# Conversion slices of 128 rows by 2816 numbers and larger descriptors in a fused attention and expert layer on eight cores

### What does this kernel compute?

```python
x = x + attention(layernorm(x))      # 16 heads, 8 chunks, scores scaled per key by lam
y = layernorm(x)
w = softmax(y @ gate_w.T) * top2_mask
h = silu(y @ gate_e.T) * (y @ up_e.T)             # 8 experts, 1408 wide
out = sum_e w_e * (h_e @ down_e.T)
out = out + sigmoid(y @ shared_gate.T) * shared(y) # shared expert, 2816 wide
return x + out
```

### What does the change do?

Each of the 70 conversion transfers now takes a slice of 128 rows by 2816 numbers, where it took 16 whole rows of 22528 (gate and up) or 64 rows of 5632 (down). The bytes of a transfer and of all of them are the same. They are issued at other places: 26 in the attention (four in each of chunks 0 to 5 and two in chunk 6), 28 in half 0 (seven per group, c = 1 to 7, where there were nine, c = 2 to 10), and 16 in half 1 (eight in each of groups 1 and 2). The loads of the shared expert's and expert 0's weights get `max_dma_last_dim=8192`.

```diff
-                    r = (e + 1) * 128 + (16 * q if q < 8 else 64 * (q - 8))
+                    r = (e + 1) * 128
                     if q < 8:
-                        pool.dma_start(d_gub[r - 128:r - 112, :], d_egu[r:r + 16, :]).then_inc(
-                            cv[e + 1], 16)
+                        c = 2816 * q
+                        pool.dma_start(d_gub[r - 128:r, c:c + 2816],
+                                       d_egu[r:r + 128, c:c + 2816]).then_inc(cv[e + 1], 16)
                     else:
-                        pool.dma_start(d_dnb[r - 128:r - 64, :], d_edn[r:r + 64, 0:5632]).then_inc(
-                            cv[e + 1], 16)
+                        c = 2816 * (q - 8)
+                        pool.dma_start(d_dnb[r - 128:r, c:c + 2816],
+                                       d_edn[r:r + 128, c:c + 2816]).then_inc(cv[e + 1], 16)
...
-                            if n >= 0 and i < 1:
+                            if 0 <= n and i < (2 if n < 6 else 1):
                                 to_bf16(1)
...
-                    pool.dma_start(bf(A0, 8192), d_sgu[:, 0:8192]).then_inc(sa_in[0], 16)
+                    pool.dma_start(bf(A0, 8192), d_sgu[:, 0:8192], max_dma_last_dim=8192).then_inc(sa_in[0], 16)
...
             for g in range(4):
-                for c in range(2, 11):
+                for c in range(1, 8):
                     filled(pool, "gu", 0, g, c, 1)
                     to_bf16(1)
...
             for g in range(4):
-                if g > 0:
-                    for c in range(1, 10):
+                if g in (1, 2):
+                    for c in range(1, 9):
                         filled(pool, "gu", 1, g, c, 1)
                         to_bf16(1)
```

More of the change, by code:

```diff
@@ L713, in _ @@
                         pool.wait_ge(x2_st[i], 16)
-                    pool.dma_start(bf(A0, 8192), d_sgu[:, 0:8192]).then_inc(sa_in[0], 16)
+                    pool.dma_start(bf(A0, 8192), d_sgu[:, 0:8192], max_dma_last_dim=8192).then_inc(sa_in[0], 16)
                     filled(pool, "v", 7, 3)
-                    pool.dma_start(bf(A0 + 4 * S_UP, 8192), d_sgu[:, 8192:16384]).then_inc(
+                    pool.dma_start(bf(A0 + 4 * S_UP, 8192), d_sgu[:, 8192:16384], max_dma_last_dim=8192).then_inc(
                         sa_in[1], 16)
-                    pool.dma_start(bf(A0 + 8 * S_UP, 6144), d_sgu[:, 16384:22528]).then_inc(
+                    pool.dma_start(bf(A0 + 8 * S_UP, 6144), d_sgu[:, 16384:22528], max_dma_last_dim=8192).then_inc(
                         sa_in[2], 16)
-                    pool.dma_start(bf(A0 + S_DN, 10240), d_sdn[:, 0:10240]).then_inc(
+                    pool.dma_start(bf(A0 + S_DN, 10240), d_sdn[:, 0:10240], max_dma_last_dim=8192).then_inc(
                         sa_in[3], 16)
@@ L724, in _ @@
             pool.wait_ge(ln2_done, NT)
-            pool.dma_start(bf(A0 + S_DN + 20480, 1024), d_sdn[:, 10240:11264]).then_inc(
+            pool.dma_start(bf(A0 + S_DN + 20480, 1024), d_sdn[:, 10240:11264], max_dma_last_dim=8192).then_inc(
                 sa_in[4], 16)
-            pool.dma_start(bf(B0, 10240), d_sgu[:, 22528:32768]).then_inc(sb_in[0], 16)
+            pool.dma_start(bf(B0, 10240), d_sgu[:, 22528:32768], max_dma_last_dim=8192).then_inc(sb_in[0], 16)
             def shared_out(h, t):
@@ L748, in _ @@
             pool.wait_ge(rt_done, NT)
-            pool.dma_start(bf(B0 + 5 * S_UP, 12288), d_sgu[:, 32768:45056]).then_inc(sb_in[1], 16)
+            pool.dma_start(bf(B0 + 5 * S_UP, 12288), d_sgu[:, 32768:45056], max_dma_last_dim=8192).then_inc(sb_in[1], 16)
             for i in range(2, 4):
                 pool.wait_ge(y_st[0][i], 16 * 4)
-            pool.dma_start(bf(B0 + S_DN, 11264), d_sdn[:, 11264:22528]).then_inc(sb_in[2], 16)
+            pool.dma_start(bf(B0 + S_DN, 11264), d_sdn[:, 11264:22528], max_dma_last_dim=8192).then_inc(sb_in[2], 16)
             filled(pool, "gu", 0, 3, 10, 1)
@@ L755, in _ @@
                 lo, n = PIECE[j]
-                pool.dma_start(bf(A0 + 2 * lo, n), d_egu[0:128, lo:lo + n]).then_inc(e0_in[j], 16)
+                pool.dma_start(bf(A0 + 2 * lo, n), d_egu[0:128, lo:lo + n],
+                               max_dma_last_dim=8192).then_inc(e0_in[j], 16)
             filled(pool, "d", 0, 3, 3, 1)
@@ L759, in _ @@
                 pool.dma_start(bf(A0 + S_DN + 11264 * o, 5632),
-                               d_edn[0:128, 5632 * o:5632 * o + 5632]).then_inc(e0_in[3 + o], 16)
+                               d_edn[0:128, 5632 * o:5632 * o + 5632],
+                               max_dma_last_dim=8192).then_inc(e0_in[3 + o], 16)
             for g in range(4):
-                if g > 0:
-                    for c in range(1, 10):
+                if g in (1, 2):
+                    for c in range(1, 9):
                         filled(pool, "gu", 1, g, c, 1)
```

### Where does the old version spend its time?

How to read it: one execution, slowest core, us unless ns; L and a number is a source line. 1 busy time by engine, 2 the same in 40 slices (tenths; PEclk the granted TensorE clock), 3 DMA queues, 4 the chain that set the end, 5 groups by cost and what they waited for, 6 DMA issues and landing times.

```text
span 1734.6 us, 28793 instructions; the slowest of 8 cores (1680.1 to 1734.6 us)
## 1 busy us (share of the span) xinstructions
PE 1426.9 (82%) x8310; PEld 741.0 (43%) x8457; DVE 607.9 (35%) x1324; ACT 479.8 (28%) x924; POOL 613.6 (35%) x572
## 2 busy tenths in 40 slices
PE   6899999863779595919999748898998988999995
PEld 4566566521234242404454314444444444444442
DVE  3355555341869484711342201121211121112111
ACT  2355555640112120202112012222222222222221
POOL 4465555310011010100111023555555554555552
PEclk9999999976899897959999968999999999999998
DMA  9754543699899999999999974857566665754222
GB/s 190 147 78 106 119 85 71 118 188 223 126 150 124 147 122 144 106 163 165 152 107 126 117 117 159 229 110 187 108 179 115 177 151 142 172 135 97 27 37 37
DMA packets 67980, 227.82 MB, mean 131 GB/s; under 512 B 36734, under 2 KB 36990, under 8 KB 59264
## 3 DMA queue, kind: packets, MB, share of 16 engines
q0 software_dynamic: 58048, 191.25, 65.8%
q1 hardware_dynamic: 9792, 34.72, 6.6%
HBM read 585.74 MB, written 100.27 MB: 395 GB/s over the span
## 4 chain that ended last, share of the span: by engine, by line
PE 49%; DMA 21%; DVE 11%; another core or an unknown queue 7%; issue 5%; DVEq 4%; ACT 2%; POOL 1%; ACTq 0%; SPq 0%; POOLq 0%
PE pb L251 47%; DVE arena L1243 7%; DMA arena<-out 5%; DMA arena<-gub,arena 5%; DMA xn2d<-arena 3%; DMA arena<-sgu 3%; DMA arena<-wk 2%; DVEq L1242 2%; DMA arena<-edn,arena 1%; DVE arena L1469 1%; DVEq L1081 1%; ACT arena L1009 1%; PE pb L562 1%; PE pb L332 1%
## 5 line engine op out<-in xcount | busy, mean ns | idle before, releaser
L251 PE MATMUL pb<-arena 128*128 (+7 forms) x7185 | 1371.8, 348 | 222.7 <-DVE arena L1469 110.7
L251 PEld LDWEIGHTS pb<-arena 128*128 128x128 bf16 (+3 forms) x7332 | 669.3, 101 | 865.6 <-issue 314.7
L1486 DVE TENSOR_TENSOR arena<-pb,arena 128x256 bf16<-128x256 f32 x234 | 91.2, 401 | 593.8 <-ACT arena L1009 573.6
L1243 DVE SCALAR_TENSOR_TENSOR arena<-arena 128x1024 bf16<-128x1024 f32 x144 | 176.5, 1225 | 107.2 <-DMA arena<-out 95.8
L1009 ACT ACTIVATE arena<-pb 128x256 bf16<-128x256 f32 x234 | 82.0, 365 | 342.8 <-PE pb L251 184.9
L784 POOL DMA_INDIRECT arena<-gub,arena x114 | 114.6, 1005 | 148.6 <-PE pb L251 115.9
L982 ACT ACTIVATE arena<-pb 128x512 bf16<-128x512 f32 x88 | 52.6, 597 | 382.8 <-PE pb L251 246.4
L793 POOL DMA_INDIRECT arena<-edn,arena x114 | 113.1, 992 | 91.4 <-PE pb L251 68.3
L878 ACT ACTIVATE arena<-pb,arena 128x256 bf16<-128x256 f32 x256 | 123.8, 567 | 60.3 <-PE pb L251 53.3
L691 POOL DMA_DIRECT2D gub<-egu x56 | 29.8, 532 | 254.6 <-PE pb L251 228.4
L1469 DVE TENSOR_TENSOR arena<-pb,arena 128x512 bf16<-128x512 f32 x88 | 60.5, 689 | 164.9 <-PE pb L251 164.6
(11 more groups left out here) (146 smaller groups left out, 588.2 us busy)
## 6 DMA issues: line engine op xcount, KB each, us to landing
gub<-egu POOLq DMA_DIRECT2D x56, 704.0 KB, 29.8
out<-arena POOLq DMA_DIRECT2D x32, 512.0 KB, 41.5
dnb<-edn POOLq DMA_DIRECT2D x14, 704.0 KB, 38.7
arena<-x SPq DMA_DIRECT2D x16, 512.0 KB, 10.9
out<-arena SPq DMA_DIRECT2D x16, 512.0 KB, 10.8
arena<-out SPq DMA_DIRECT2D x16, 512.0 KB, 27.0
xn2d<-arena SPq DMA_DIRECT2D x16, 256.0 KB, 12.0
arena<-sgu POOLq DMA_DIRECT2D x2, 2048.0 KB, 21.1
```

The costliest lines, as they stand in the source:

```text
L251: return pe.matmul(o, a, b, start=first, stop=last, skip_group_check=True)
L1243: i = dve.scalar_tensor_tensor(bf(JUNK, C), f32(TP[t % 4], C), 1.0, f32(GWB + 4096 * ((e + 1) % 9), C), ALU.mult, ALU.mult, accum_out=lg[: ...
L1486: dve.tensor_tensor(bf(HR[t % 2] + 512 * g, n), PB[bank][:, n:2 * n], bf(SGR[q % 2], n), ALU.mult).then_inc(sig, 1)
```

### How long did it take before?

| what | value |
|---|---|
| three runs, median (lowest to highest) | 1745.91 us (1727.6 to 1812.32) |
| profiled execution, its own time | 1736.15 us |
| its span (slowest of 8 cores; all: 1680.1 to 1734.6) | 1734.6 us |
| TensorE matmul busy | 1426.9 us (82%) |
| VectorE, ScalarE, GpSimd busy | 607.9, 479.8, 613.6 us |
| software DMA queue (issued by GpSimd) | 58048 packets, 191.25 MB, 65.8% of the 16 engines' span |
| hardware DMA queue (issued by SyncE) | 9792 packets, 34.72 MB, 6.6% |
| chain of waits, shares of the span | PE 49%, DMA 21%, DVE 11% |

### What was expected?

The prediction took the DMA engines to bound half 0 of the shared expert. Its terms, -40 - 8 - 5 + 8 = -45 us on the profiled 1736, gave about 1695 us, range 1650 to 1738.

### What happened to the run time?

Change in run time: -4.5%.

The changed kernel takes 1647.57 us (median of four runs, 1645.94 to 1705.21), the kernel before 1736.76 us; the ratio is 0.9554 with a 95% interval of 0.9502 to 0.9606. It compares only runs in the faster of the chip's two states, so it is not the quotient of the two medians, each of which includes one slow run. The profiled execution took 1646.41 us, its span is 1644.8 us on core 1 (all cores: 1609.3 to 1644.8).

What follows compares the result with a forecast made beforehand.

Steps and rivals of the forecast that it cites:

- Half 0 is bound by DMA: Shared expert, half 0: DMA engines busy 0.95 to 1.02; TensorE idles 108.2 us behind VectorE, which waits 95.8 us for readback.
- Eight conversions fewer in half 0: Half 0: 28 conversions instead of 36 take away 13% of the DMA work, about 40 us, out of VectorE's 95.8 us.
- a shorter wait for sgu: Half 0: fewer transfers in flight shorten the 14.3 us wait for the shared expert's gate and up weights by about 8.
- The sum of 48: Half 0: the two forecast savings, -40 us from DMA work and -8 us from the wait for sgu.
- The split: Half 0: 40 us to come out of VectorE's readback wait, 8 us out of the wait for sgu.
- The price per conversion: Each conversion was counted as 0.704 MB at some 140 GB/s; twelve more in the attention are 60 us of DMA work.
- The attention pays 8 us: Attention: 12 more conversions, 60 us of DMA work in about 370 us on a share of 0.66, cost 8 us.
- Half 1 gives 5 us: Half 1: conversions end a group earlier, so the first gathers find a freer queue; about 5 us gained.
- Slices and loads change little: Conversions and weight loads: the new shape and larger load descriptors change little, as the bytes are the same; no us given.
- The slower side: Strided slices move slowly or take engines from the readback; VectorE's 95.8 us grow by 40, time 1785 us; slower by over 2%: 0.08.
- The forecast of 45 us: Whole kernel: -40 - 8 - 5 + 8 = -45 us on the profiled 1736; faster by over 2%: 0.57.

### Why the prediction came out on the right side and too small

The main cause of the 4.5% is where the conversions are issued. They cost DMA time wherever they stand, but the DMA engines have time to spare in the attention (a busy share of 0.40 to 0.49 from 100 to 300 us) and next to none while the shared expert runs (0.97 to 1.02 from 430 to 940 us). With the new places alone the kernel took 0.960 of the time before (0.942 to 0.977), with the new slices alone 1.002, with the argument at the loads alone 1.000.

Four moments show where the time went (us, medians of the eight cores of one profiled execution each):

| moment | before | whole change | places alone | whole change without the argument at the loads |
|---|---|---|---|---|
| TensorE goes on behind its first long wait in half 0 | 441.5 | 422.5 | 442.8 | 443.3 |
| TensorE goes on behind the last load of sgu, in half 1 | 773.1 | 708.5 | 720.3 | 723.2 |
| first gather of expert weights (the routed blocks begin) | 1037.7 | 951.6 | 964.0 | 966.5 |
| end | 1711.6 | 1634.8 | 1638.5 | 1640.5 |

So the attention's side gave 19 us, half 0 with its end 46, half 1 some 22, and the routed blocks took 7 back. (sgu are the shared expert's gate and up weights.)

- **Half 0 is bound by DMA, and VectorE's readback of x from `out` hands the delay to TensorE.** Right. With eight conversions moved from half 0 to the attention, and half 1 untouched, the ratio was 0.965, and VectorE's wait for the readback fell from a median of 92.4 to 61.0 us over the cores.
- **Eight conversions fewer in half 0 are worth 40 us, and 8 more by a shorter wait for sgu.** The sum of 48 was close: this relief alone brought the first gather of expert weights 47.5 us forward. The split was not. TensorE's wait behind the load of sgu stayed in the whole change at 14.5 us (14.3 before); what shrank there was VectorE's wait for a store into `out`, from 22.2 to 9.6 us. The price per conversion was too low. It was taken from bytes, 0.704 MB (704 KB are 0.721 MB) at 140 GB/s, 5 us; its own packets in half 0 take 6.4 us of all 16 engines, and the busy share of the attention rises by 7.4 us for each one added. An estimate of 8 x 6.4 = 51 us for the relief is near the 47.5 without any term for sgu. That it is the number of conversions that counts, and not that the last of each group is issued three steps earlier, is argued and not shown.
- **The attention pays 8 us for its twelve more conversions.** Failed by its size: with the new places alone it paid about 1 us. The DMA share from 100 to 300 us rose from 0.40 and 0.49 to 0.82 (the 0.66 of the prediction was read from 200 to 400 us). The first readback behind it was issued at 415.0 us, at 419.1 before, but TensorE's wait for it grew from 34 to 40 us, and it went on at 442.8 instead of 441.5. Filling idle DMA time cost next to nothing on the chain.
- **Half 1 gives 5 us, by a freer queue for the first gathers.** Too small by about 15. The new places of half 1 alone brought the first gather 19.5 us forward, a ratio of 0.988. The prediction saw the gathers (TensorE's wait fell from 19.1 to 10.5 us) and overlooked the stores into `out`. They run in GpSimd's queue behind conversions issued every 4 us, and each takes the 16 engines 6.4 us or more. In the kernel before ScalarE waited 21.3 us for one of them before it could write its tile again, and TensorE 14.0 us for ScalarE; with eight conversions in each of two groups instead of nine, nine and two, ScalarE's wait was 5.1 us and TensorE had none for it.
- **Slices and loads change little, since the bytes are the same.** Right for each of them alone, on wrong grounds. The prediction spoke of larger descriptors of the loads; they became smaller (12 x 128 packets of 8 KB and more turned into 6912 smaller ones), and so did those of the conversions. The smaller ones of the conversions alone shortened half 0 by some 26 us, as the readback landed after 15.8 instead of 27.0 us, and then lengthened the wait for the stores from 22.2 to 51.6 us at the boundary, so that TensorE went on at 776 us in both. The smaller ones of the loads let SyncE's stores at the end of the attention land sooner (14 to 15 us instead of 27 to 28 on core 1, with the argument alone). With the argument alone that head start was gone by the end of half 0, but on top of the other two parts of the change 15 us of it were left at the first gather (951.6 against 966.5). The prediction had put this term at nothing.
- **The slower side**, strided slices that move more slowly and take the engines from the readback: did not come. The conversions did land later (44.1 against 29.8 us at the places of before), but the readback landed sooner (15.8 against 27.0 us), so they gave way to it instead of taking from it.

The forecast of 45 us thus missed about 32 of the 77 us that the ratio of 0.9554 makes of some 1737. The moments above place them: the attention's side gave 19 us where a cost of 8 was forecast, nearly all of it by the argument at the loads; half 0 gave 46 where 48 was forecast; half 1 gave 22 instead of 5; and the routed blocks took 7, for which there was no term and for which no run shows a cause. The side of the forecast was no luck, as the relief of half 0 carried most of the gain by the path that it named; that its 48 us fit so well is in part luck, as a price too low and a saving behind sgu that did not come made up for each other. How much of the argument's 15 us reaches the total time stays open, as the ratios with and without it, 0.9554 (0.9502 to 0.9606) and 0.9605 (0.9462 to 0.9747), overlap.

### What carries over to other kernels?

Background transfers belong where the DMA row of the profile has low digits, and their price is to be read as engine time (the time of their own packets, or what the busy share gains when they are added), not as bytes over the rate: 6.4 to 7.4 us here against 5. Ask which transfers with a waiting reader share their queue: a backlog of bulk transfers delays a later store of the same queue, even when the readers in another queue are well served. A descriptor size shifts time between queues at equal bytes, so a gain before one wait has to be followed to the next wait before it is counted.

### What did the runs show of the hardware?

The size of packets in one queue decided how fast another queue was served. With conversions in pieces of 5.6 KB instead of packets of 8 KB and more, at the same places and bytes, the readback of 512 KB went from 27.0 to 15.8 us and the conversions from 29.8 to 44.1 us. There the shape of the transfers changed too (128 rows instead of 16 or 64), but not with `max_dma_last_dim=8192` at the loads alone, which made 6912 packets out of 1536: SyncE's stores beside those loads went from 26.9 to 14.1 us (into `out`) and from 27.7 to 15.1 us (into `xn2d`), medians on core 1 between 340 and 400 us. TensorE's granted clock was 0.89 over half 0 when TensorE was idle for 62 of 297 us, and 0.97 when it was idle for 19 of 244; 1.00 is its level of 2.4 GHz.
